# C row of state 1 by TensorE, both ternary sums ahead of GpSimd's products, inputs and diagonals a step earlier, and one state's input back on ScalarE

## The chip, the cores and the metric

The kernel runs on all 8 cores of one Trainium2 chip. Each core takes two of the sixteen sequences and runs the same program; nothing is exchanged between cores. The metric is the device time in microseconds (us) of the slowest core.

## The reference, cut to what matters

A decoder block on `x` (16 x 128 x 256): a Mamba mixer, a WKV attention against `ctx_2048`, and a linear layer with ternary weights, each on a layer norm and with a residual. The change lies in the mixer and in the ternary weights:

```python
proj = input_states @ in_proj_w;  hidden, gate = jnp.split(proj, 2, axis=-1)
u = jax.nn.silu(causal_conv(hidden) + conv_b)          # 512 channels, 4 taps
dt_in, Bc, Cc = jnp.split(u @ x_proj_w, [128, 144], axis=-1)      # 16 states
dt = jax.nn.softplus(dt_in @ dt_proj_w + dt_proj_b);  A = -jnp.exp(A_log)
def step(state, xs):
    dt_t, B_t, C_t, u_t = xs
    dA = jnp.exp(dt_t[:, :, None] * A[None])
    state = state * dA + (dt_t * u_t)[:, :, None] * B_t[:, None, :]
    return (state, jnp.einsum('bin,bn->bi', state, C_t))
y = (y + u * D) * jax.nn.silu(gate);  return y @ out_proj_w
...
scale = jnp.mean(jnp.abs(weight))                      # 256 x 256
w_t = jnp.clip(jnp.round(weight / (scale + EPS)), -1.0, 1.0)
w_ste = weight + (w_t * scale - weight)
return x @ w_ste.T + bias
```

## The kernel before

Everything is in float32. A "cell" is one state `n` (0 to 15), one block `m` of 128 channels (0 to 3) and, for TensorE, one sequence `b` (0 or 1) of 128 steps. Cells are put together to units, which one scan of VectorE treats at once. Units 0 to 3 are the four blocks of state 0 (`early`, 256 columns each); units 4 to 7 are states 1 and 2, half a state each (512 columns); units 8 to 16 are states 3 to 11, one each (1024 columns); the five tail units 17 to 21 hold the last four states by pairs, first for b = 0 and then for b = 1: p0 and l0, then p1, l1a and l1b. `RING_FROM` is 4 and `TAIL_FROM` is 17.

Each unit passes through four engines.

- ScalarE writes `decay` = exp(dt * A), one cell pair at a time (L631), and for some (n, b) the scan's input in the other layout, `scan_in` = dtuT * B (`scan_input`, L572).
- TensorE's `fill(k)` writes the scan's source to a ring of two places in PSUM: by one transpose of `scan_in` per cell (L311), or, for the (n, b) in `by_diagonal`, by one matmul of `dtuT` with a diagonal matrix `diag_b` that holds B (L308, two instructions per cell). `BOTH_BY_DIAGONAL` names the states from 3 on that take the diagonal for both sequences; otherwise b = 0 goes by ScalarE (`by_act`) and b = 1 by diagonal. The tail goes by ScalarE.
- VectorE scans (`scan`, L857) and makes the diagonals, one with L902 and two with L899.
- GpSimd multiplies the state by the replicated row `c_rep` of C (L1044). TensorE's `add_up(k)` transposes and sums these products into y (L321).

The order on each engine is written out by hand and every engine runs its queue in order. `fill(k)` waits for scan k - 2 (a free place in the ring), for its diagonals and for its `scan_in`; `scan(k)` waits for the fill, for the decays and for `add_up(k - 6)`; `add_up(k)` waits for GpSimd's product. In the main loop TensorE adds unit k - 5 behind fill k. The tail is a list of calls (L486 to L515), in which `residual` (L465) may write its bank only when ScalarE has read the gate (`gate_ok`, L684), and ScalarE reads the gate behind its last four `scan_input` calls: (12, 1), (13, 1), (14, 1), (15, 1).

The C rows go to DRAM and come back replicated by four transfers on SyncE (`C_CHUNKS`: state 1, state 2, states 3 to 6, states 7 to 15); row 0 is spread by TensorE (`spread`, L384) and copied by ScalarE (L657). The ternary weights take three VectorE steps (`ternary`, L821 to L827) and two GpSimd sums, L1028 ahead of all products and L1047 behind the product of unit 7.

Of the kernel before, what the change touches and what calls it, by code (L numbers as in the profile page):

```python
# [41 lines left out]
GATE_AFTER = [12, 15]  # L42
BY_BATCH = 4
SUM_LAG = 5
BOTH_BY_DIAGONAL = (5, 8)


def build_decoder(nc, x, ctxT, hid_w, gate_w, x_proj_w, dt_proj_w, out_proj_w, ffn_wT, ffn_b, vectors, out):
# [51 lines left out]
    with ExitStack() as ctx:  # L100
        def sb(name, shape):
            return ctx.enter_context(nc.sbuf_tensor(name, shape, F32))
# [3 lines left out]


        ident = sb("ident", [P, P])
        one_row = sb("one_row", [2 * NSTATE, 2, P])
        ones = sb("ones", [P, P])  # L110
        w_hid = sb("w_hid", [P, MT, CT, P])
        w_gate = sb("w_gate", [P, CT, INTER])
# [13 lines left out]
        for width in (MT * KCONV, MT, MT, MT, CT, CT, MT * NSTATE):  # L126
# [70 lines left out]

        ld = {k: sem("ld_" + k) for k in ("x0", "x1", "vec", "w_hid0", "w_hid1", "w_gate", "w_x", "w_dt", "w_ffn", "w_out",
                                           "ffn_b", "ctx")}
        C_CHUNKS = [(1, 2), (2, 3), (3, 7), (7, NSTATE)]  # L200
        ld_c = [sem(f"ld_c{i}") for i in range(len(C_CHUNKS))]
        c_stored, out_stored = sem("c_stored"), sem("out_stored")
        ident_ok, consts_ok, a_ok = sem("ident_ok"), sem("consts_ok"), sem("a_ok")
# [86 lines left out]
        def _(pe):  # L290
# [88 lines left out]
            def dt_product(m):  # L379
                nc.tensor.matmul(psum[:, 4 + m, 0:TOK], w_dt[:, m * P:(m + 1) * P], dt_in[:, :], start=True, stop=True).then_inc(dt_mm, 1)  # L380

            def spread(i, bank):

                return nc.tensor.matmul(psum[:, bank, 0:TOK], one_row[:, i, :], bcT[:, :], start=True, stop=True)  # L384

            pe.wait_ge(bonus_ok, CT + 4)
            pe.wait_ge(upd_ok, CT + 2)
# [21 lines left out]
            def transposed_product(h):  # L409

                pe.wait_ge(dt_ok, 2 * h + 2)
                pe.wait_ge(dtu_ok, 2 * h + 2)
                for b in range(NB):
                    for i in range(2):
                        last = nc.tensor.transpose(psum[:, 4 + 2 * h, (2 * b + i) * P:(2 * b + i + 1) * P],
                                                   dtu[:, 2 * h + i, b * T:(b + 1) * T], ident[:, :])
                last.then_inc(dtu_tr, 1)

            pe.wait_ge(one_row_ok, 2)
            pe.wait_ge(bc_ok, 1)  # L420
            spread(0, 0).then_inc(b_spread, 1)
            spread(1, 1).then_inc(c_spread, 1)
# [3 lines left out]
                                           ident[0:NSTATE, 0:NSTATE])  # L426
            last.then_inc(b_tr, 1)
            transposed_product(1)
            pe.wait_ge(ld["w_gate"], 16)
            pe.wait_ge(tern_scale, 2)  # L430
            gate_product(0)

            def start_y(b):

                pe.wait_ge(skip_ok, MT)
                pe.wait_ge(c0_ok, 1) if b else pe.wait_ge(in_early, MT)
                for m in range(MT):
                    nc.tensor.matmul(psum[:, b, m * P:(m + 1) * P], skipped[:, m, b * T:(b + 1) * T], ident[:, :],
                                     start=(m == 0), stop=True, is_transpose=True, skip_group_check=True)
# [49 lines left out]
                add_up(k)  # L489
            fill(l0)  # L490
            add_up(TAIL_FROM - 3)
            add_up(TAIL_FROM - 2)
            fill(p1)
            add_up(TAIL_FROM - 1)
            fill(l1a)
            fill(l1b)
            add_up_tail(p0)
            residual(0)
            add_up_tail(l0)
# [59 lines left out]
        def _(act):  # L559
# [101 lines left out]
            for i in range(DIAGS_ACT):  # L661
                diagonal(i)
            transposed_dtu(1)
            decays(RING_FROM)
            decays(RING_FROM + 1)

# [70 lines left out]
        def _(dve):  # L737
# [120 lines left out]
                                             0.0, ALU.mult, ALU.add).then_inc(scan_ok, 1)  # L858

            ternary(0)  # L860
            step_times_u(0)
            step_times_u(1)
            ternary(1)
            step_times_u(2)
            dve.wait_ge(bc_mm, 1)
            nc.vector.tensor_copy(bcT[:, :], psum[0:2 * NSTATE, 1, 0:TOK]).then_inc(bc_ok, 1)
            step_times_u(3)
            ternary(2)
            early_input(0)
            scan(0)  # L870
            dve.wait_ge(b_tr, 1)
            nc.vector.tensor_copy(b_col[:, :, :].rearrange("p b n -> p (b n)"), psum[:, 3, 0:NB * NSTATE]).then_inc(b_ok, 1)
            for m in range(1, MT):
                early_input(m)
                scan(m)

            def gated(j):

# [6 lines left out]

            ahead = DIAGS_ACT
            for k in range(RING_FROM, UNITS):
                needed = max(n for n, _ in units[min(k + 1, UNITS - 1)])
                while ahead < len(by_diagonal) and by_diagonal[ahead][0] <= needed:
                    n, b = by_diagonal[ahead]  # L890
                    count = NB if (n, 1 - b) in by_diagonal[ahead:] else 1
                    if ahead + count > DIAGS:
                        dve.wait_ge(ring_ok, last_unit_of[by_diagonal[ahead + count - 1 - DIAGS]] + 1 - RING_FROM)
                    dve.wait_ge(b_ok, 1)
                    at = ahead % DIAGS
                    if count == NB:
                        assert at + NB <= DIAGS
                        both = ident[:, :].rearrange("p (a t) -> p a t", a=1).broadcast_to((P, NB, P))
                        nc.vector.tensor_tensor(diag_b[:, at:at + NB, :], both, b_col[:, :, n:n + 1].broadcast_to((P, NB, P)),  # L899
                                                ALU.mult).then_inc(diag_dve, NB)  # L900
                    else:
                        nc.vector.tensor_scalar(diag_b[:, at, :], ident[:, :], b_col[:, b, n:n + 1], None,  # L902
                                                ALU.mult).then_inc(diag_dve, 1)
                    ahead += count
                scan(k)
                if k == UNITS - 2:
                    gated(0)
                    gated(1)
                if by_vector(k):
                    dve.wait_ge(ld_c[-1], 16)  # L910
                    dve.wait_ge(scan_ok, k + 1)
                    s, cs = tail_product(k)
                    nc.vector.tensor_tensor(s, s, cs, ALU.mult).then_inc(prod_dve, 1)
# [78 lines left out]
        def _(pool):  # L992
# [4 lines left out]

            pool.wait_ge(ident_ok, 2)
            pool.wait_ge(consts_ok, 1)
            for i, row in enumerate((0, NSTATE)):  # L1000
                nc.gpsimd.tensor_scalar(one_row[:, i, :], ones[0:2 * NSTATE, :], ident[0:2 * NSTATE, row:row + 1], None,
                                        ALU.mult).then_inc(one_row_ok, 1)

# [21 lines left out]
                nc.gpsimd.tensor_scalar(skipped[:, m, :], u[:, m, :], skip[:, m:m + 1], None, ALU.mult).then_inc(skip_ok, 1)  # L1025

            pool.wait_ge(tern_ok, 3)
            nc.gpsimd.tensor_tensor(w_ste[:, :, :], w_ste[:, :, :], w_ffn[:, :, :], ALU.subtract).then_inc(tern_ok, 1)  # L1028
            for k in range(UNITS):
                if by_vector(k):  # L1030
                    continue
                if k == 0:
                    pool.wait_ge(c0_ok, 1)
                ns = [n for n, _ in units[k]]
                for i, (n0, n1) in enumerate(C_CHUNKS):
                    if n0 in ns:
                        pool.wait_ge(ld_c[i], 16)
                pool.wait_ge(scan_ok, k + 1)
                if k < TAIL_FROM:
                    s = unit_states(k).rearrange("p (m t) -> p m t", t=TOK)  # L1040
                    cs = c_rep[:, ns[0]:ns[0] + 1, :].broadcast_to((P, len(ns), TOK))
                else:
                    s, cs = tail_product(k)
                nc.gpsimd.tensor_tensor(s, s, cs, ALU.mult).then_inc(prod_ok, 1)  # L1044
                if units[k][-1] == (SPLIT - 1, MT - 1):
                    pool.wait_ge(tern_ok, 4)
                    nc.gpsimd.tensor_tensor(w_ste[:, :, :], w_ste[:, :, :], w_ffn[:, :, :], ALU.add).then_inc(tern_ok, 1)  # L1047

            pool.wait_ge(ld["ffn_b"], 16)
            for b in range(NB):  # L1050
# [49 lines left out]
```

## Time and profile before

| | |
|---|---|
| median of 3 runs | 84.3 us (84.25 to 84.55) |
| profiled execution | 84.57 us |
| its spans, first to last instruction | 82.6, 81.6, 82.3, 82.3, 82.5, 82.2, 82.8, 82.4 us (cores 0 to 7) |
| TensorE busy on core 6 | 75.3 us (91%) |
| VectorE | 69.0 us (83%) |
| ScalarE | 61.0 us (74%) |
| GpSimd | 52.0 us (63%) |

The slowest core is 6, and the page and the rows below are its own where nothing else is said. Its span is 1.77 us shorter than the execution. A busy share is a mean over the whole program. The mixer's scans run from about 20 to 63 us, and there four engines take turns on each unit, so the waits of that stretch say more than the shares. A timeline row gives the start, the length, the engine, line, operation and tiles, and in brackets the idle time ahead of it and what ended it.

### The profile page before, as it was taken

The page shows a single profiled execution, that of the slowest core. Times are in us where ns is not written, and L with a number is a line of the kernel's source. Part 1 is how long each engine was busy: PE and PEld are TensorE (multiplying, and loading weights), DVE is VectorE, ACT ScalarE, POOL GpSimd, SP SyncE. Part 2 cuts the span into 40 slices and gives each one's busy share as a digit, 9 for nine tenths or more (in the row PEclk, how much of TensorE's full clock was granted, in tenths as well). Part 3 has the DMA queues.
Part 4 walks back from the last instruction along what each step waited for, and adds up shares of the span by engine and source line. Part 5 has one row for each costly group of instructions (what it writes and reads, how often), then busy time and mean ns, then how long its engine had stood idle before and what let it go on. Part 6 is the DMA issues. An engine that isn't in the chain of part 4 may idle for free.

```text
span 82.8 us, 1489 instructions; the slowest of 8 cores (81.6 to 82.8 us)
## 1 busy us (share of the span) xinstructions
PE 75.3 (91%) x520; PEld 64.3 (78%) x520; DVE 69.0 (83%) x117; ACT 61.0 (74%) x137; POOL 52.0 (63%) x44
## 2 busy tenths in 40 slices
PE   4979999988999789898999999999999999999750
PEld 4959854735688589797799989999989889898430
DVE  5089689788899889999999998998979552999960
ACT  2467897699999999999999999999903052363250
POOL 5405679905663999899999999899996000001500
PEclk9999999999999999999999999999999999999999
DMA  1997900000029999620000000000000000000003
GB/s 14 245 223 224 328 36 0 0 0 8 16 30 115 315 339 259 274 68 0 0 0 0 0 0 0 8 0 0 0 0 0 0 0 8 0 0 0 4 0 127
DMA packets 2631, 5.47 MB, mean 66 GB/s; under 512 B 432, under 2 KB 1344, under 8 KB 2496
## 3 DMA queue, kind: packets, MB, share of 16 engines
q1 hardware_dynamic: 2336, 4.98, 21.7%
q10 hardware_dynamic: 288, 0.39, 1.7%
q8 instruction: 4, 0.07, 0.4%
q14 instruction: 3, 0.02, 0.1%
HBM read 5.10 MB, written 0.28 MB: 65 GB/s over the span
## 4 chain that ended last, share of the span: by engine, by line
PE 69%; DVE 15%; issue 6%; DMA 4%; ACT 2%; DVEq 0%
PE psum L321 14%; PE psum L308 12%; PE psum L311 8%; DVE state L857 6%; PE psum L456 4%; PE psum L360 4%; DMA xin<-x 4%; PE psum L294 4%; PE psum L368 3%; PE psum L554 3%; PE psum L374 3%; PE psum L533 2%; PE psum L380 2%; PE psum L334 2%; DVE psum L839 2%
## 5 line engine op out<-in xcount | busy, mean ns | idle before, releaser
L1044 POOL TENSOR_TENSOR state<-state,c_rep 128x1024 f32<-128x1024 f32 (+1 forms) x17 | 34.8, 2061 | 2.2 <-DMA c_rep<-c_rows 1.4
L857 DVE TENSOR_TENSOR_SCAN state<-decay,psum 128x1024 f32<-128x1024 f32 (+1 forms) x13 | 25.3, 1949 | 1.0 <-PE psum L308 1.0
L631 ACT ACTIVATE decay<-dt,A_neg 128x254 f32<-128x254 f32 x48 | 20.2, 500 | 0.0
L308 PE MATMUL psum<-diag_b,dtuT 128*128 128x128 f32 x120 | 18.0, 279 | 0.8 <-DVE diag_b L902 0.4
L308 PEld LDWEIGHTS psum<-diag_b,dtuT 128*128 128x128 f32 x120 | 16.0, 191 | 2.2 <-DVE state L857 0.8
L321 PE MATMUL psum<-ident,state 128*128 128x128 f32 x120 | 15.6, 273 | 0.0
L321 PEld LDWEIGHTS psum<-ident,state 128*128 128x128 f32 x120 | 13.7, 141 | 1.3 <-issue 1.1
L311 PE MATMUL psum<-ident,scan_in 128*128 128x128 f32 x60 | 11.9, 274 | 0.6 <-DVE state L857 0.6
L572 ACT ACTIVATE scan_in<-dtuT,b_col 128x512 f32<-128x512 f32 x15 | 10.2, 715 | 0.0
L294 PE MATMUL psum<-ones 128*128 128x128 f32 x56 | 9.1, 322 | 1.0 <-DVE eps L750 1.0
L1052 POOL TENSOR_TENSOR x3b<-x,ffn_bias 128x256 f32<-128x256 f32 x2 | 1.5, 727 | 13.6 <-DVE x L957 13.6
L857 DVE TENSOR_TENSOR_SCAN state<-tail_decay,psum 128x1024 f32<-128x1024 f32 (+1 forms) x5 | 9.1, 1845 | 0.3 <-PE psum L311 0.3
L294 PEld LDWEIGHTS psum<-ones 128*128 128x128 f32 x56 | 8.5, 236 | 1.0 <-DVE eps L750 1.0
L311 PEld LDWEIGHTS psum<-ident,scan_in 128*128 128x128 f32 x60 | 7.6, 142 | 1.0 <-DVE state L857 1.0
L631 ACT ACTIVATE tail_decay<-dt,A_neg 128x254 f32<-128x254 f32 x16 | 6.6, 501 | 0.0
L694 ACT ACTIVATE z<-psum 128x256 f32<-128x256 f32 x4 | 1.3, 382 | 5.7 <-PE psum L330 5.7
L795 DVE SCALAR_TENSOR_TENSOR conv<-psum,vec,conv 128x254 f32<-128x254 f32 (+2 forms) x9 | 4.2, 479 | 1.0 <-ACT conv L600 0.7
L456 PE MATMUL psum<-w_out,z 128*128 128x256 f32 x16 | 4.0, 385 | 0.0
L334 PE MATMUL psum<-w_gate,xnT 128*128 128x512 f32 x8 | 3.9, 594 | 0.0
L1044 POOL TENSOR_TENSOR early<-early,c_rep 128x256 f32<-128x256 f32 x4 | 2.9, 730 | 1.4 <-DVE early L857 1.3
L1025 POOL TENSOR_SCALAR skipped<-u,vec 128x256 f32<-128x256 f32 x4 | 3.7, 947 | 0.0
L360 PE MATMUL psum<-xnT,w_hid 128*128 128x256 f32 x16 | 3.7, 384 | 0.0
(137 smaller groups left out, 119.6 us busy)
## 6 DMA issues: line engine op xcount, KB each, us to landing
c_rep<-c_rows SPq DMA_DIRECT2D x1, 1152.0 KB, 12.9
w_gate<-gate_w SPq DMA_DIRECT2D x1, 512.0 KB, 8.4
c_rep<-c_rows SPq DMA_DIRECT2D x1, 512.0 KB, 9.9
w_out<-out_proj_w SPq DMA_DIRECT2D x1, 512.0 KB, 13.7
w_x<-x_proj_w SPq DMA_DIRECT2D x1, 320.0 KB, 6.4
w_hid<-hid_w ACTq DMA_DIRECT2D x1, 256.0 KB, 4.4
w_hid<-hid_w SPq DMA_DIRECT2D x1, 256.0 KB, 4.6
w_dt<-dt_proj_w SPq DMA_DIRECT2D x1, 256.0 KB, 7.5
```

The source lines that it names most:

```text
L294: nc.tensor.matmul(psum[:, bank, HID:HID + P], ones[:, :], ones[:, :], start=True, stop=True)
L308: last = nc.tensor.matmul(to, dtuT[:, b, cols], diag_b[:, (made - 1) % DIAGS, :], start=True, stop=True)
L311: last = nc.tensor.transpose(to, scan_in[:, by_act.index((n, b)) % INPUTS, cols], ident[:, :])
L321: last = nc.tensor.matmul(psum[:, b, m * P:(m + 1) * P], unit_states(k)[:, i * T:(i + 1) * T], ident[:, :], start=False, stop=True, is_tra ...
L334: last = nc.tensor.matmul(psum[:, 2 + b, :], xnT[:, c, b * T:(b + 1) * T], w_gate[:, c, :], start=(c == 0), stop=(c == CT - 1))
L360: last = nc.tensor.matmul(psum[:, 2 + m, 0:TOK], w_hid[:, m, c, :], xnT[:, c, :], start=(c == 0), stop=(c == CT - 1))
L456: last = nc.tensor.matmul(psum[:, 2 + b, 0:HID], z[:, m, b * T:(b + 1) * T], w_out[:, m, :], start=False, stop=(m == MT - 1), skip_group_c ...
L572: nc.scalar.activation(scan_in[:, i % INPUTS, :], dtuT[:, b, :], ACT.Copy, scale=b_col[:, b, n:n + 1]).then_inc(in_act, 1)
L631: nc.scalar.activation(to, dt[:, m, :].rearrange("p (b t) -> p b t", b=NB)[:, :, 1:T], ACT.Exp, scale=A_neg[:, m, n:n + 1]).then_inc(decay ...
L795: nc.vector.scalar_tensor_tensor(acc[:, :, j:T], hid[:, :, 0:T - j], taps[:, tap:tap + 1], acc[:, :, j:T], ALU.mult, ALU.add).then_inc(con ...
L857: nc.vector.tensor_tensor_scan(unit_states(k), by.rearrange("p c t -> p (c t)"), source, 0.0, ALU.mult, ALU.add).then_inc(scan_ok, 1)
L1044: nc.gpsimd.tensor_tensor(s, s, cs, ALU.mult).then_inc(prod_ok, 1)
```

## The change

- The C row of state 1 comes from TensorE (a third one-hot row in `one_row`, one more `spread`, into the second half of bank 1) and is copied by one more ScalarE instruction; the transfer of that row is gone, and GpSimd's unit 4 waits for the copy.
- `BOTH_BY_DIAGONAL` loses state 8: its b = 0 input is now a ScalarE `scan_input`, and `fill(13)` has four transposes in the place of four diagonal matmuls.
- VectorE makes its diagonals one unit earlier, and issues the early inputs of state 0 one block ahead of the scans. The ternary steps stand closer together and earlier.
- GpSimd does both ternary sums ahead of all its products, once the four `dtu` products of VectorE are done.
- In the tail `fill(p1)` stands ahead of `add_up(15)`, and `add_up(16)` behind the fills l1a and l1b.

```diff
-BOTH_BY_DIAGONAL = (5, 8)
+BOTH_BY_DIAGONAL = (5,)
-        C_CHUNKS = [(1, 2), (2, 3), (3, 7), (7, NSTATE)]
+        C_CHUNKS = [(2, 3), (3, 7), (7, NSTATE)]
...
             transposed_product(1)
+            pe.wait_ge(c0_ok, 1)
+            spread(2, 1, 1).then_inc(c_spread, 1)
             pe.wait_ge(ld["w_gate"], 16)
...
             add_up(TAIL_FROM - 3)
+            fill(p1)
             add_up(TAIL_FROM - 2)
-            fill(p1)
-            add_up(TAIL_FROM - 1)
             fill(l1a)
             fill(l1b)
+            add_up(TAIL_FROM - 1)
             add_up_tail(p0)
...
             transposed_dtu(1)
+            act.wait_ge(c_spread, 2)
+            nc.scalar.activation(c_rep[:, 1, :], psum[:, 1, TOK:2 * TOK], ACT.Copy).then_inc(c0_ok, 1)
             decays(RING_FROM)
...
             early_input(0)
+            early_input(1)
             scan(0)
...
-            for m in range(1, MT):
-                early_input(m)
-                scan(m)
+            early_input(2)
+            scan(1)
+            early_input(3)
+            scan(2)
+            scan(3)
...
-                needed = max(n for n, _ in units[min(k + 1, UNITS - 1)])
+                needed = max(n for n, _ in units[min(k + 2, UNITS - 1)])
...
             pool.wait_ge(tern_ok, 3)
+            pool.wait_ge(dtu_ok, MT)
             nc.gpsimd.tensor_tensor(w_ste[:, :, :], w_ste[:, :, :], w_ffn[:, :, :], ALU.subtract).then_inc(tern_ok, 1)
+            pool.wait_ge(tern_ok, 4)
+            nc.gpsimd.tensor_tensor(w_ste[:, :, :], w_ste[:, :, :], w_ffn[:, :, :], ALU.add).then_inc(tern_ok, 1)
...
-                if units[k][-1] == (SPLIT - 1, MT - 1):
-                    pool.wait_ge(tern_ok, 4)
-                    nc.gpsimd.tensor_tensor(w_ste[:, :, :], w_ste[:, :, :], w_ffn[:, :, :], ALU.add).then_inc(tern_ok, 1)
```

TensorE in the tail, before, from the fill of l0 on (the first two rows) to the fill of l1a:

```order
L311 MATMUL psum<-ident,scan_in 128x128 [waits in_act,scan_ok]
L311 MATMUL psum<-ident,scan_in 128x128 [waits in_act] x7
L321 MATMUL psum<-ident,state 128x128 [waits prod_ok]
L321 MATMUL psum<-ident,state 128x128 x7
L321 MATMUL psum<-ident,state 128x128 [waits prod_ok]
L321 MATMUL psum<-ident,state 128x128 x7
L311 MATMUL psum<-ident,scan_in 128x128 [waits in_act,scan_ok]
L311 MATMUL psum<-ident,scan_in 128x128 [waits in_act] x7
L321 MATMUL psum<-ident,state 128x128 [waits prod_ok]
L321 MATMUL psum<-ident,state 128x128 x7
L311 MATMUL psum<-ident,scan_in 128x128 [waits in_act,scan_ok]
L311 MATMUL psum<-ident,scan_in 128x128 [waits in_act] x3
```

The same place now:

```order
L311 MATMUL psum<-ident,scan_in 128x128 [waits in_act,scan_ok]
L311 MATMUL psum<-ident,scan_in 128x128 [waits in_act] x7
L321 MATMUL psum<-ident,state 128x128 [waits prod_ok]
L321 MATMUL psum<-ident,state 128x128 x7
L311 MATMUL psum<-ident,scan_in 128x128 [waits in_act,scan_ok]
L311 MATMUL psum<-ident,scan_in 128x128 [waits in_act] x7
L321 MATMUL psum<-ident,state 128x128 [waits prod_ok]
L321 MATMUL psum<-ident,state 128x128 x7
L311 MATMUL psum<-ident,scan_in 128x128 [waits in_act,scan_ok]
L311 MATMUL psum<-ident,scan_in 128x128 [waits in_act] x3
```

The fill of p1, which needs ScalarE's inputs (12, 1) and (13, 1), has moved ahead of eight sums, and the eight sums of unit 16, which stood between it and l1a, have moved out.

ScalarE from the decays of unit 12 to those of unit 14, before:

```order
L572 ACTIVATE scan_in<-dtuT,b_col 128x512
L631 ACTIVATE decay<-dt,A_neg 128x2x127 [waits scan_ok]
L631 ACTIVATE decay<-dt,A_neg 128x2x127 x3
L631 ACTIVATE decay<-dt,A_neg 128x2x127 [waits scan_ok]
L631 ACTIVATE decay<-dt,A_neg 128x2x127 x3
L572 ACTIVATE scan_in<-dtuT,b_col 128x512
L631 ACTIVATE decay<-dt,A_neg 128x2x127 [waits scan_ok]
L631 ACTIVATE decay<-dt,A_neg 128x2x127 x3
```

The same place now (lines are two further down):

```order
L574 ACTIVATE scan_in<-dtuT,b_col 128x512
L633 ACTIVATE decay<-dt,A_neg 128x2x127 [waits scan_ok]
L633 ACTIVATE decay<-dt,A_neg 128x2x127 x3
L574 ACTIVATE scan_in<-dtuT,b_col 128x512
L633 ACTIVATE decay<-dt,A_neg 128x2x127 [waits scan_ok]
L633 ACTIVATE decay<-dt,A_neg 128x2x127 x3
L574 ACTIVATE scan_in<-dtuT,b_col 128x512 [waits ring_ok]
```

One `scan_in`, that of (8, 0), has come in between the decays of units 12 and 13; what stands behind it in the queue is otherwise the same.

VectorE from the first 512-column scan (unit 4) on, before:

```order
L857 SCALAR_TENSOR_TENSOR state<-decay,psum 128x512 [waits ring_ok,decay_ok]
L899 TENSOR_TENSOR diag_b<-ident,b_col 128x256 [waits b_ok]
L857 SCALAR_TENSOR_TENSOR state<-decay,psum 128x512 [waits ring_ok,decay_ok] x2
L902 TENSOR_SCALAR diag_b<-ident,b_col 128x128 [waits b_ok,ring_ok]
L857 SCALAR_TENSOR_TENSOR state<-decay,psum 128x512 [waits ring_ok,decay_ok]
L902 TENSOR_SCALAR diag_b<-ident,b_col 128x128 [waits b_ok,ring_ok]
L857 SCALAR_TENSOR_TENSOR state<-decay,psum 128x1024 [waits ring_ok,decay_ok]
```

The same place now:

```order
L906 TENSOR_TENSOR diag_b<-ident,b_col 128x256 [waits b_ok]
L861 SCALAR_TENSOR_TENSOR state<-decay,psum 128x512 [waits ring_ok,decay_ok] x2
L909 TENSOR_SCALAR diag_b<-ident,b_col 128x128 [waits b_ok,ring_ok]
L861 SCALAR_TENSOR_TENSOR state<-decay,psum 128x512 [waits ring_ok,decay_ok]
L909 TENSOR_SCALAR diag_b<-ident,b_col 128x128 [waits b_ok,ring_ok]
L861 SCALAR_TENSOR_TENSOR state<-decay,psum 128x512 [waits ring_ok,decay_ok]
L906 TENSOR_TENSOR diag_b<-ident,b_col 128x256 [waits b_ok,ring_ok]
L861 SCALAR_TENSOR_TENSOR state<-decay,psum 128x1024 [waits ring_ok,decay_ok]
```

Each diagonal stands one scan further ahead of the fill that reads it.

## Rows read from the trace of the kernel before

**Rows 1.** Windows: busy time and instructions by engine, 24.4 to 56 us
```profile
core 6: us, PE busy (x) PEld busy (x) DVE busy (x) ACT busy (x) POOL busy (x), PEclk, DMA share, GB/s
24.40:56.00 31.60, 30.18 (x251) 27.88 (x250) 30.64 (x26) 31.58 (x73) 29.23 (x16) 1.00 0.33 91
```

**Rows 2.** The chain that ended last, in order: start, length, what
```profile
38.13 0.33 PE psum L311
...
38.80 0.11 PE psum L311
...
41.10 1.89 PE psum L308 x16
...
77.14 0.04 issue
```

**Rows 3.** Timeline of ScalarE
```profile
20.10 0.38 ACT L657 ACTIVATE c_rep<-psum 128x256 f32<-128x256 f32 x1
20.39 0.50 ACT L631 ACTIVATE decay<-dt,A_neg 128x254 f32<-128x254 f32 x1
...
25.90 0.72 ACT L572 ACTIVATE scan_in<-dtuT,b_col 128x512 f32<-128x512 f32 x1
26.51 1.70 ACT L631 ACTIVATE decay<-dt,A_neg 128x254 f32<-128x254 f32 x4
...
53.32 2.55 ACT L572 ACTIVATE scan_in<-dtuT,b_col 128x512 f32<-128x512 f32 x4
...
57.19 1.03 ACT L684 ACTIVATE gate<-psum 128x1024 f32<-128x1024 f32 x1
```

**Rows 4.** Timeline of TensorE
```profile
18.97 1.10 PE L384 MATMUL psum<-bcT,one_row 32*128 32x256 f32 x4 [0.60 <-DVE bcT L866]
...
23.02 1.95 PE L308 MATMUL psum<-diag_b,dtuT 128*128 128x128 f32 x16
24.80 1.04 PE L438 MATMUL psum<-ident,skipped 128*128 128x128 f32 x8
26.03 2.20 PE L308 MATMUL psum<-diag_b,dtuT 128*128 128x128 f32 x16 [0.19 <-DVE diag_b L899]
...
56.41 1.04 PE L311 MATMUL psum<-ident,scan_in 128*128 128x128 f32 x8
57.28 1.04 PE L321 MATMUL psum<-ident,state 128*128 128x128 f32 x8
...
59.90 0.60 PE L465 MATMUL psum<-xin,ident 128*128 128x256 f32 x2
60.33 1.04 PE L321 MATMUL psum<-ident,state 128*128 128x128 f32 x8
```

**Rows 5.** Groups by line and form: the diagonal matmuls, with what they waited for
```profile
L308 PE MATMUL psum<-diag_b,dtuT 128*128 128x128 f32 x120 | 18.0, 279 | 0.8 <-DVE diag_b L902 0.4 <-DVE diag_b L899 0.4
```

**Rows 6.** Timeline of VectorE and GpSimd around the first single diagonal, and later
```profile
28.40 0.86 DVE L902 TENSOR_SCALAR diag_b<-ident,b_col 128x128 f32<-128x128 f32 x1
...
30.31 0.26 DVE L902 TENSOR_SCALAR diag_b<-ident,b_col 128x128 f32<-128x128 f32 x1
...
26.67 5.14 POOL L1044 TENSOR_TENSOR state<-state,c_rep 128x512 f32<-128x512 f32 x4 [1.41 <-DMA c_rep<-c_rows]
...
27.91 1.26 POOL L1044 TENSOR_TENSOR state<-state,c_rep 128x512 f32<-128x512 f32 x1
...
57.60 2.37 POOL L1044 TENSOR_TENSOR state<-state,c_rep 128x1024 f32<-128x1024 f32 x1
```

**Rows 7.** Core spans; ScalarE's last four inputs and residual(0), cores 0 and 2
```profile
core 0: 82.6 us, clock 0.992
core 2: 82.3 us, clock 1.000
...
53.57 2.56 ACT L572 ACTIVATE scan_in<-dtuT,b_col 128x512 f32<-128x512 f32 x4
...
59.72 0.60 PE L465 MATMUL psum<-xin,ident 128*128 128x256 f32 x2
...
53.42 2.57 ACT L572 ACTIVATE scan_in<-dtuT,b_col 128x512 f32<-128x512 f32 x4
...
59.40 0.60 PE L465 MATMUL psum<-xin,ident 128*128 128x256 f32 x2
```

More of the change, by code:

```diff
@@ L108, in build_decoder @@
         ident = sb("ident", [P, P])
-        one_row = sb("one_row", [2 * NSTATE, 2, P])
+        one_row = sb("one_row", [2 * NSTATE, 3, P])
         ones = sb("ones", [P, P])
@@ L380, in dt_product, with spread @@
                 nc.tensor.matmul(psum[:, 4 + m, 0:TOK], w_dt[:, m * P:(m + 1) * P], dt_in[:, :], start=True, stop=True).then_inc(dt_mm, 1)
-            def spread(i, bank):
-                return nc.tensor.matmul(psum[:, bank, 0:TOK], one_row[:, i, :], bcT[:, :], start=True, stop=True)
+            def spread(i, bank, half=0):
+                return nc.tensor.matmul(psum[:, bank, half * TOK:(half + 1) * TOK], one_row[:, i, :], bcT[:, :], start=True, stop=True)
             pe.wait_ge(bonus_ok, CT + 4)
@@ L417, in transposed_product @@
                 last.then_inc(dtu_tr, 1)
-            pe.wait_ge(one_row_ok, 2)
+            pe.wait_ge(one_row_ok, 3)
             pe.wait_ge(bc_ok, 1)
@@ L435, in start_y @@
                 pe.wait_ge(skip_ok, MT)
-                pe.wait_ge(c0_ok, 1) if b else pe.wait_ge(in_early, MT)
+                pe.wait_ge(c0_ok, 2) if b else pe.wait_ge(in_early, MT)
                 for m in range(MT):
@@ L860, in _ @@
             ternary(0)
+            ternary(1)
             step_times_u(0)
+            ternary(2)
             step_times_u(1)
-            ternary(1)
             step_times_u(2)
@@ L867, in _ @@
             step_times_u(3)
-            ternary(2)
             early_input(0)
+            early_input(1)
             scan(0)
@@ L999, in _ @@
             pool.wait_ge(consts_ok, 1)
-            for i, row in enumerate((0, NSTATE)):
+            for i, row in enumerate((0, NSTATE, NSTATE + 1)):
                 nc.gpsimd.tensor_scalar(one_row[:, i, :], ones[0:2 * NSTATE, :], ident[0:2 * NSTATE, row:row + 1], None,
@@ L1031, in _ @@
                     continue
-                if k == 0:
-                    pool.wait_ge(c0_ok, 1)
+                if k in (0, RING_FROM):
+                    pool.wait_ge(c0_ok, 1 + units[k][0][0])
                 ns = [n for n, _ in units[k]]
```

## The prediction, made blind

> **What bounds the kernel now.** I read the chain of waits first. From 38.13 us to the end of the output projection it names TensorE alone; before that it alternates between VectorE's scans and TensorE's fills. So a gain ahead of 38 us is worth something only if TensorE can run earlier through the whole stretch behind it. TensorE takes work from three engines there, and the windows tell which of these could not follow. Between 24.4 and 56 us ScalarE is busy 31.58 of 31.60 us [rows 1]. It never waits, so nothing makes it late, but whatever is added to its queue arrives at its far end in full. VectorE (30.64) and GpSimd (29.23) have gaps [rows 1]. The question is how far ScalarE is ahead at the last place where TensorE reads from it, which is the tail.
>
> That place is `fill(p1)`. It starts at 56.41 [rows 4]. It takes, cell by cell, (12, 1) and (13, 1), the first two of ScalarE's last four inputs. These four run from 53.32 for 2.55 us [rows 3]; with 0.71 us for one, they are a step of (2.55 - 0.71) / 3 = 0.61 apart, and the second ends at 53.32 + 0.61 + 0.71 = 54.64. The lead is 1.8 us.
>
> **What the change does, part by part.**
>
> ScalarE gets two instructions. The copy of C row 1 is like that of row 0, behind which the next one starts 20.39 - 20.10 = 0.29 us later [rows 3]. The input of (8, 0) costs 26.51 - 25.90 = 0.61 [rows 3]. With no idle time to take it up, all behind it is late by 0.29 + 0.61 = **0.90 us**: (13, 1) ends at 55.54. The gate, which ended at 57.19 + 1.03 = 58.22 [rows 3], ends at 59.12, still ahead of `residual(0)` at 59.90 [rows 4]. Neither new instruction waits: the spread is issued a microsecond earlier, and the ring places of (8, 0) are long free.
>
> TensorE. The tail swap puts `fill(p1)` ahead of `add_up(15)`, one group of eight, 57.28 - 56.41 = 0.87 us [rows 4]; TensorE would reach it at 56.41 - 0.87 = 55.54 with no other gain. The fill of state 8 took 1.89 us with diagonals alone [rows 2]; eight transposes take 0.87, so half and half is 1.38 and saves 0.5. A diagonal or two that TensorE waited for, 0.8 us in all [rows 5], are now ready a scan earlier. Against that stands one spread, half of a row of two that took 1.10 in all [rows 4], so 0.4 to 0.6 us, ahead of the gate product and of the fills that start at 23.02. It lies on the path there: fills, 24.80, 26.03 follow with one pause of 0.19 [rows 4]. So the first 512-column scan is not earlier, whatever VectorE gains with its earlier inputs, and the new order is worth nothing until unit 6. The new waits cost nothing more: the spread waits for ScalarE's copy of row 0, done at 20.10 + 0.38 = 20.48 [rows 3], and the sums' start (L438, at 24.80 before [rows 4]) for the copy of row 1, which ScalarE reaches some 2 us sooner. Together TensorE reaches `fill(p1)` between 55.5 (if the spread eats all that the earlier diagonals give) and about 54.0 (if every stall goes). For the sum the value within that range does not matter: **at either end it arrives and waits** for (13, 1).
>
> The stall of VectorE. On core 6 a single diagonal took 0.86 us in place of 0.26 [rows 6], and it ended at 29.26, 0.09 after a GpSimd product that started at 27.91 and ran 1.26 [rows 6]. GpSimd was late because it had waited 1.41 us for the transferred row of state 1 [rows 6]. The change ends this: the product of unit 4 can follow its scan. That is 0.6 us, on core 6 and, to a smaller part, on cores whose row also landed late; it too ends at the wait in `fill(p1)`. The Trainium skill, SBUF — State Buffer, section "Who interferes with whom", says that VectorE in a two-port mode and GpSimd exclude each other for a whole instruction, whoever issues first. The trace agrees with the 0.86. By that rule a diagonal in the long products could cost up to one product; that is a rival below.
>
> The sum on core 6. (13, 1) ends at 55.54, TensorE follows 0.04 later [rows 2], at 55.58. Seven transposes are left of the fill, a first one after a pause costs some 0.06 more than the usual 0.11 (0.33 against 0.11 in the chain, most of it the depth of the array [rows 2]): 0.82. Then four groups of eight stand ahead of `residual(0)` (`add_up(15)`, l1a with l1b, `add_up(16)`, p0), where one stood fewer behind the fill before: 4 x 0.87 = 3.49. `residual(0)` starts at 55.58 + 0.82 + 3.49 = **59.89**, against 59.90. The wait takes exactly what the rest gives. What follows has not changed in work, and nothing else is late: GpSimd's product for l0 ended at 57.60 + 2.37 = 59.97 before [rows 6], and is wanted only at 60.33 [rows 4]; l1a's input, the third of four, ends at 55.26 + 0.90 = 56.2 (counted by the same steps), and l1a starts after 57.2.
>
> The sum on the other cores is the same formula, and there it does not come out even: input (13, 1) + 0.90 + 0.04 + 0.82 + 3.49. Core 0: the second input ends at 53.57 + 0.61 + 0.71 = 54.89, `residual(0)` moves from 59.72 to 60.14, **+0.42** [rows 7]. Core 2: 53.42 + 0.61 + 0.72 = 54.75, from 59.40 to 60.00, **+0.60** [rows 7]. Cores without a long diagonal ran 0.6 us closer to ScalarE before, and they lose that. New spans: core 0 82.6 + 0.42 = 83.0, core 2 82.3 + 0.60 = 82.9 [rows 7], core 6 as it was, 82.8. The slowest goes from 82.8 to 83.0, +0.2.
>
> The parts with no price. GpSimd's third one-hot row falls into an idle stretch at the start. Both ternary sums now stand between the `dtu` products and the first product of state 0; GpSimd begins its products later by at most one sum, and TensorE adds them ten microseconds later. What hides this is the lag of the sums; without it the cost would be one 512-column GpSimd instruction, 1.3 us. One transfer less only makes the others earlier.
>
> **How the 84.57 stands to the median.** The profiled execution is 0.27 us above the median of 84.3. +0.2 on its own time is 84.8. On an execution at the median it is +0.2 if core 6's kind of stall set the time there too, and up to +0.6 if a core without it did. I take +0.3 on the median: **84.6**.
>
> **The rivals.**
>
> 1. *The same wait, but the slowest core was an undisturbed one* (slower). The median execution ends 0.27 us ahead of the profiled one; if its slowest core is like core 2, the time is 84.3 + 0.6 = 84.9. It decides where the late transfer did not hit the core that is latest at ScalarE. For it: cores 1, 2, 3 and 7 show no long diagonal. Against it: the profiled execution, where the latest core at ScalarE (core 0) lay between the two.
>
> 2. *TensorE paces, not ScalarE* (faster). If TensorE kept what it gained, its bound would be the gate: 59.12 + 0.04 against 59.90, a gain of 0.7, and 84.3 - 0.7 = 83.6. For it: the lead of 1.8 us before and everything that is taken off TensorE. Against it: ScalarE has 0.02 us of idle time in 31.6, and the swap asks for (13, 1) some 1.5 to 2 us sooner. It would need ScalarE's additions to be hidden, of which no row shows a sign.
>
> 3. *The lock turns against VectorE* (slower). Scans that run ahead of GpSimd meet a product of 2.37 us [rows 6] with each diagonal. Mostly the rest of it is short, since scan and product last about the same; but once a product wins the race, up to 2.37 us are gone. TensorE has 0.1 to 1.5 us of spare time at `fill(p1)`, so one such loss brings about +1 us: 85.3. It decides where a diagonal is issued right after a product has started. Against it: at 29.18 a waiting diagonal went ahead of the next product, which GpSimd had ready.
>
> **How the numbers follow.** The forecast, ScalarE's late input with +0.1 to +0.4, has 0.45. Rival 1 has 0.33, rival 2 0.10, rival 3 0.06; 0.06 are left for a cause I do not see, either way. The range leaves out most of rival 3 and the outer half of rival 2: 83.8 to 85.1. 0.5% is 0.42 us, about what a measurement of this kernel tells from no change: faster than 83.88 has 0.12, within it 0.47, slower than 84.72 has 0.41.
>
> **What the profile after would show.** Right: ScalarE's four last inputs start 0.9 us later than now (54.2 on a core like 6) with no idle time before; `fill(p1)` starts before 55.2 and carries an idle time of some 0.5 to 1.5 us released by `scan_in`; the diagonals are short early on; the fill of unit 13 takes 1.3 to 1.4. TensorE then has more idle time than before and the time is about the same. The differences between `residual(0)` and the end of (13, 1) plus 4.35 vanish on all cores. Wrong: `fill(p1)` does not wait, ScalarE shows a gap between 24 and 56 us, or diagonals of over 1 us stand in VectorE's timeline.

## The result and the profile after

| | before | after |
|---|---|---|
| median, same chip | 84.3 us (84.02 to 84.72) | 85.28 us (84.85 to 85.83) |
| profiled execution | 84.57 us | 84.85 us |
| TensorE / VectorE / ScalarE / GpSimd busy | 75.3 / 69.0 / 61.0 / 52.0 us | 76.0 / 68.8 / 61.9 / 52.4 us |

The ratio is 1.0106, interval [1.0069, 1.0143]: slower, above the end of the range (85.1). One more execution, 87.51, is in the median but outside the ratio and the span of times in the table; what made it so is met below. (In many executions, of the kernel before as well, some cores had a mean clock of about 0.82; such executions are in no ratio, such cores in no comparison or count, and an execution without one is called undisturbed here.)

The page's busy times and chain of the kernel after (slowest core, 0), and the chain of the kernel before:

```profile
PE 76.0 (91%) x518; PEld 64.9 (78%) x518; DVE 68.8 (83%) x117; ACT 61.9 (74%) x139; POOL 52.4 (63%) x45
...
ACT 47%; PE 45%; issue 3%; DVE 2%; DVEq 0%
```

```profile
PE 69%; DVE 15%; issue 6%; DMA 4%; ACT 2%; DVEq 0%
```

The chain that ended last is now almost half ScalarE (47%). In the kernel before ScalarE had 2% of it, and from 38 us on it named TensorE alone [rows 2]. The windows, with the columns of [rows 1], answer to those rows:

```profile
24.40:56.00 31.60, 30.19 (x254) 28.02 (x253) 30.43 (x24) 31.60 (x72) 28.47 (x15) 1.00 0.25 73
```

ScalarE is busy 31.60 of 31.60 us, so it again has nothing to take up an addition with. Where that comes out is the tail; timeline of ScalarE, then of TensorE, on core 0, answering to [rows 3, 4]:

```profile
54.28 2.56 ACT L574 ACTIVATE scan_in<-dtuT,b_col 128x512 f32<-128x512 f32 x4
...
58.16 1.02 ACT L688 ACTIVATE gate<-psum 128x1024 f32<-128x1024 f32 x1
```

```profile
55.15 0.30 PE L311 MATMUL psum<-ident,scan_in 128*128 128x128 f32 x1 [0.35 <-ACT scan_in L574]
55.67 0.98 PE L311 MATMUL psum<-ident,scan_in 128*128 128x128 f32 x7 [0.22 <-ACT scan_in L574]
...
57.37 1.04 PE L311 MATMUL psum<-ident,scan_in 128*128 128x128 f32 x8
58.24 1.91 PE L321 MATMUL psum<-ident,state 128*128 128x128 f32 x16
59.99 0.60 PE L467 MATMUL psum<-xin,ident 128*128 128x256 f32 x2
```

`fill(p1)` waits 0.35 for (12, 1) and 0.22 for (13, 1), then TensorE runs without a pause to `residual(0)`, at 59.99. Cores start at slightly different times, so from here `residual(0)` is counted from each core's first `decay`. It is 40.68 us behind it on seven cores (within 0.01), and on all seven 4.37 behind the end of (13, 1). Before it was 40.08 on cores 1, 2, 3 and 7 and 40.25, 40.44, 40.64 and 40.68 on cores 0, 5, 4 and 6.

VectorE's timeline, answering to [rows 6]: the first single diagonal takes 0.48, where 0.86 stood on core 6 before, and the second 0.26.

```profile
27.34 0.48 DVE L909 TENSOR_SCALAR diag_b<-ident,b_col 128x128 f32<-128x128 f32 x1
28.89 0.26 DVE L909 TENSOR_SCALAR diag_b<-ident,b_col 128x128 f32<-128x128 f32 x1
```

The groups by line and form show what the change did gain ([rows 5] had 0.8 us of waiting in the first of these), and where a new wait stands: the transposes wait 0.6 for ScalarE, which they did not before, beside 0.8 for VectorE (0.6 before).

```profile
L308 PE MATMUL psum<-diag_b,dtuT 128*128 128x128 f32 x112 | 17.0, 276 | 0.0
...
L311 PE MATMUL psum<-ident,scan_in 128*128 128x128 f32 x64 | 13.3, 277 | 1.4 <-DVE state L861 0.8 <-ACT scan_in L574 0.6
```

Core 3 is the eighth. Its windows (the last three numbers are the granted clock, the DMA share and GB/s), then TensorE's timeline there, then on core 0:

```profile
18.00:21.00 3.00, 2.67 (x15) 1.95 (x16) 2.48 (x8) 2.99 (x7) 2.26 (x2) 0.99 0.09 13
21.00:24.40 3.40, 3.40 (x5) 1.24 (x5) 2.61 (x5) 3.40 (x11) 3.20 (x5) 0.50 0.83 216
24.40:30.00 5.60, 5.21 (x43) 4.74 (x42) 4.00 (x6) 5.60 (x15) 2.51 (x2) 1.00 0.94 250
```

```profile
20.75 1.04 PE L384 MATMUL psum<-bcT,one_row 32*128 32x256 f32 x2
21.72 3.29 PE L334 MATMUL psum<-w_gate,xnT 128*128 128x512 f32 x4
```

```profile
21.48 0.69 PE L384 MATMUL psum<-bcT,one_row 32*128 32x256 f32 x2
22.11 1.98 PE L334 MATMUL psum<-w_gate,xnT 128*128 128x512 f32 x4
```

The granted clock of core 3 was 0.50, 1.2 GHz, for 3.41 us from the third spread on, and the gate product took 3.29 in place of 1.98. TensorE did not catch up: it came to `fill(p1)` too late to wait, and `residual(0)` is at 41.36. This core had started early, so its span was only 83.0. In the other executions the slowest core mostly was such a one: 85.47 (core 3: 83.7 us, mean clock 0.979), 85.83 (core 7: 84.0, 0.980), 85.28 (core 6: 83.5, 0.978). In the 87.51 two cores had a clock of 0.960. Two causes, then: a wait that was forecast, and a clock that was not.

### The profile page after: what moved, and what is told of

It reads as the page before. It is cut to its first block, busy times and chain, and to the rows that moved or that the text cites. A ratio compares the mean times of both kernels' runs of the same rounds, so it can differ in the third digit from the quotient of the medians.

```text
span 83.1 us, 1487 instructions; the slowest of 8 cores (82.5 to 83.1 us)
## 1 busy us (share of the span) xinstructions
PE 76.0 (91%) x518; PEld 64.9 (78%) x518; DVE 68.8 (83%) x117; ACT 61.9 (74%) x139; POOL 52.4 (63%) x45
## 4 chain that ended last, share of the span: by engine, by line
ACT 47%; PE 45%; issue 3%; DVE 2%; DVEq 0%
ACT decay L633 23%; ACT scan_in L574 10%; PE psum L294 9%; ACT tail_decay L633 7%; PE psum L321 6%; PE psum L458 4%; PE psum L360 4%; PE psum L368 3%; PE psum L556 3%; PE psum L535 2%; PE psum L311 2%; ACT dt L629 2%; PE psum L525 1%; PE psum L374 1%; PE psum L330 1%
## 5 line engine op out<-in xcount | busy, mean ns | idle before, releaser
L308 PE MATMUL psum<-diag_b,dtuT 128*128 128x128 f32 x112 | 17.0, 276 | 0.0
L311 PE MATMUL psum<-ident,scan_in 128*128 128x128 f32 x64 | 13.3, 277 | 1.4 <-DVE state L861 0.8
L574 ACT ACTIVATE scan_in<-dtuT,b_col 128x512 f32<-128x512 f32 x16 | 11.0, 719 | 0.0
L294 PE MATMUL psum<-ones 128*128 128x128 f32 x56 | 9.9, 339 | 1.0 <-DVE eps L754 1.0
L311 PEld LDWEIGHTS psum<-ident,scan_in 128*128 128x128 f32 x64 | 8.2, 142 | 2.5 <-DVE state L861 1.3
L294 PEld LDWEIGHTS psum<-ones 128*128 128x128 f32 x56 | 9.2, 253 | 1.0 <-DVE eps L754 1.0
L705 ACT ACTIVATE k_upd<-psum 128x254 f32<-128x254 f32 x2 | 0.8, 384 | 3.6 <-PE psum L525 3.6
```

Source lines behind the costliest of these rows:

```text
L294: nc.tensor.matmul(psum[:, bank, HID:HID + P], ones[:, :], ones[:, :], start=True, stop=True)
L308: last = nc.tensor.matmul(to, dtuT[:, b, cols], diag_b[:, (made - 1) % DIAGS, :], start=True, stop=True)
L311: last = nc.tensor.transpose(to, scan_in[:, by_act.index((n, b)) % INPUTS, cols], ident[:, :])
L574: nc.scalar.activation(scan_in[:, i % INPUTS, :], dtuT[:, b, :], ACT.Copy, scale=b_col[:, b, n:n + 1]).then_inc(in_act, 1)
```

## The experiments

The theory: **(A)** ScalarE's input (13, 1) is 0.9 later and the tail asks for it sooner; **(B)** the third spread, a product that uses 32 of the array's 128 rows, brings TensorE's clock down on some cores. The rival to B: any product put in that place does it, or the new tail does, or chance.

**e1 and e8, the changed kernel twice more, on two chips.**

> The changed kernel once more, nothing edited, to have it beside the next three. Two theories for why it took 85.28 and not 84.8. Clock theory: in a part of the executions one or more cores get the lower TensorE clock for some microseconds around the gate product (21 to 24 us), as core 3 did in the profile (1.2 GHz from 20.97 for 3.41 us); a core that is otherwise at 83.0 then ends at 83.6 to 84.0. So some cores should show a mean clock near 0.978 and, where such a core is late at ScalarE, the execution is over 85.2. Input theory alone (ScalarE's late input (13, 1)): all executions lie at 84.7 to 84.9 and no clock below 0.99 stands beside a long span. Expected median 85.1.

> The changed kernel unedited, beside the three others, since e1 left few executions to compare. Input theory alone: 84.7 to 84.9. With the clock theory: part of the executions above 85.2, median 85.0 to 85.4, and one to three cores of the profile with 3.4 us at 1.2 GHz that start at 20.9 to 21.7 us.

e8: ratio 1.0106 [1.0054, 1.0158], the same as the first; its undisturbed times go from 84.92 to 87.52, and the two highest, 86.5 and 87.52, are outside the ratio. e1 had one undisturbed time, 87.07. In its profile cores 1, 2 and 7 lost the clock near the gate product, core 7 for 6.83 us (span 85.3 us, `residual(0)` at 43.01); its windows:

```profile
21.00:24.40 3.40, 3.40 (x9) 1.55 (x9) 3.31 (x8) 3.40 (x10) 3.40 (x5) 0.59 0.59 28
24.40:30.00 5.60, 5.60 (x29) 4.57 (x28) 1.96 (x2) 5.44 (x13) 1.09 (x2) 0.64 0.99 260
```

So the low clock lasted twice as long here as on core 3 of the first profile, and it falls on other cores each time.

**e2, the changed kernel with the old tail order.**

```diff
             add_up(TAIL_FROM - 3)
-            fill(p1)
             add_up(TAIL_FROM - 2)
-            fill(l1a)
-            fill(l1b)
+            fill(p1)
             add_up(TAIL_FROM - 1)
+            fill(l1a)
+            fill(l1b)
```

> The changed kernel with the tail's order as before: add_up(15) ahead of fill(p1), add_up(16) ahead of l1a and l1b. Input theory: fill(p1) is reached one group (0.87 us) later, so the wait for (13, 1) goes, and residual(0) is bound by the gate, which ends 3.57 us behind (13, 1): residual(0) stands about 3.6 us behind the end of (13, 1) in place of 4.37, spans fall by 0.75 us, the time by about 0.7. If the swap were not the place of the loss: within 0.2 us of the changed kernel. Clock theory: the share of cores with a lowered clock stays as it is.

`residual(0)` came 3.62 behind (13, 1) on all eight cores, at 39.94: 0.74 us earlier. TensorE on core 5:

```profile
55.55 1.18 PE L311 MATMUL psum<-ident,scan_in 128*128 128x128 f32 x8
...
58.32 1.04 PE L321 MATMUL psum<-ident,state 128*128 128x128 f32 x8
59.32 0.70 PE L467 MATMUL psum<-xin,ident 128*128 128x256 f32 x2
```

The wait in the fill is nearly gone (1.18 for the usual 1.04), and now the gate is late by 0.13 (58.32 and eight sums of 0.87 in all make 59.19). That is part A. But the ratio was 1.0058 [1.0007, 1.0109], times 84.2 to 85.45 and one of 86.6. Three executions without a core under 0.985 had 84.2, 84.43 and 84.63, as the kernel before; the others, with one or more, had 84.79, 85.34, 85.45 and 86.6. The new tail is not the cause of the clock.

**e3, the changed kernel with C row 1 by transfer again** (no third spread, no second copy).

```diff
-        C_CHUNKS = [(2, 3), (3, 7), (7, NSTATE)]
+        C_CHUNKS = [(1, 2), (2, 3), (3, 7), (7, NSTATE)]
...
-            pe.wait_ge(c0_ok, 1)
-            spread(2, 1, 1).then_inc(c_spread, 1)
...
-            nc.scalar.activation(c_rep[:, 1, :], psum[:, 1, TOK:2 * TOK], ACT.Copy).then_inc(c0_ok, 1)
```

> The changed kernel without the third spread and ScalarE's second copy: row 1 of C comes by a transfer as before; the rest of the change stays. Input theory: ScalarE's queue loses 0.29 us, so (13, 1) and residual(0) come 0.29 earlier: 0.3 us less, where no core's product of unit 4 is late enough to matter. Clock theory with the spread as cause: no core shows the lower clock at 21 to 24 us any more, and the median falls to about 84.5. Clock theory without the spread as cause (the day, or the other edits): as many cores near 0.978 as in the changed kernel, and 84.8.

`residual(0)` at 40.42, 0.26 earlier, still 4.37 behind (13, 1): the copy's share of A. No core at a low clock. Undisturbed times 84.48 and 85.01, too few for a ratio.

**e4 and e5, the kernel before with one product added at the place of the third spread**, its result unread: in e4 the spread (32 rows, two instructions of 256 columns), in e5 products of ones over all 128 rows (four of 128 columns).

```diff
             transposed_product(1)
+            pe.wait_ge(c0_ok, 1)
+            spread(2, 1, 1)
```

```diff
             transposed_product(1)
+            pe.wait_ge(c0_ok, 1)
+            keep_awake(2, 1)
```

> The kernel before with one thing added: the third spread ahead of the gate product (0.44 us of TensorE), whose result nobody reads; it leaves the output as it is. Clock theory with the spread as cause: cores with a clock near 0.978 appear, and the median rises by 0.5 us or more, to 84.8 or above. If the spread only costs its own time: the fills start 0.44 us later, of which a part is taken up by the pause of 0.19 to 0.36 us ahead of fill(6): +0.1 to +0.4 us, and no core near 0.978.

> The kernel before with two products of 128 x 128 (128 columns each) of the constant ones, and the same wait for ScalarE's first copy, where e4 had the third spread: as long on TensorE (0.44 us and the restarts), but with all 128 rows of the array in use instead of 32. Nobody reads the result; the output is as before. If the lower clock comes of the spread's small use of the array, the clock stays up and the time is that of the delay alone, 84.3 + 0.1 to 0.4. If it comes of the delay or of one more pause in TensorE's work at that place, the time is spread upwards as in e4 (84.9 to 87.4). If e4's rise was the delay alone, both read the same and no profile shows a lowered clock.

e4: 1.0126 [1.0001, 1.025], single times up to 87.42, with cores at mean clocks of 0.973 and 0.960. e5: 1.0004 [0.9977, 1.003], seven times between 84.39 and 84.73, no such core. TensorE, e4 core 6, then e5 core 3:

```profile
21.46 0.69 PE L384 MATMUL psum<-bcT,one_row 32*128 32x256 f32 x2
22.09 1.98 PE L334 MATMUL psum<-w_gate,xnT 128*128 128x512 f32 x4
```

```profile
21.47 0.61 PE L294 MATMUL psum<-ones 128*128 128x128 f32 x4
21.91 1.88 PE L334 MATMUL psum<-w_gate,xnT 128*128 128x512 f32 x4
```

The spread alone brings the low clocks; a product of about the same length over all rows does not. The times of e4 are not B alone: its profile has no low core, and there `residual(0)` stands at 40.73 on all eight, 0.65 later than the 40.08 of before, a delay above the 0.1 to 0.4 expected. In e5 it stands at 40.36. The wide product puts the gate product, on the path here, 0.44 in place of 0.63 behind its own start.

**e7, all three spreads together, earlier**, and both C rows copied by one ScalarE instruction (with the old tail and `residual(0)` behind the sums of l0).

```diff
-            spread(1, 1).then_inc(c_spread, 1)
+            spread(1, 1)
+            spread(2, 1, 1).then_inc(c_spread, 1)
```

> The changed kernel with the third spread right behind the second, both read by one copy of ScalarE behind the decays of unit 2, the tail's old order, and residual(0) behind the sums of l0. TensorE pays 0.44 us and no restart for the row, ScalarE 0.2 in place of 0.28 us. Input theory: as e6 or 0.1 us worse, since the fills start 0.4 later; cores whose transferred row came late gain up to 0.6 on it. Clock theory: if the little-used product anywhere in that stretch lowers the clock, times over 84.5 turn up again; if only its place ahead of the gate product did, they do not.

1.0032 [0.9983, 1.0082], with low clocks on cores 6 and 7 from 21.3 on (spans 83.0 and 83.2, the others 81.4 to 82.7). Moving the narrow product does not end it: 9 of 74 cores had a low clock, against 43 of 160 in the changed kernel.

**e9, e13, e16, the changed kernel with its spreads over all 128 rows**: `bcT` filled up with zeros, so the sums are the same.

```diff
-bcT = sb("bcT", [2 * NSTATE, TOK])
+bcT = sb("bcT", [P, TOK])
-one_row = sb("one_row", [2 * NSTATE, 3, P])
+one_row = sb("one_row", [P, 3, P])
...
+            nc.gpsimd.memset(bcT[:, :], 0.0).then_inc(one_row_ok, 1)
-                nc.gpsimd.tensor_scalar(one_row[:, i, :], ones[0:2 * NSTATE, :], ident[0:2 * NSTATE, row:row + 1], None,
+                nc.gpsimd.tensor_scalar(one_row[:, i, :], ones[:, :], ident[:, row:row + 1], None,
```

> The changed kernel with its three spreads over all 128 rows of the array: the B and C rows stand in a tile of 128 rows whose other 96 are zero, and so do the one-hot rows; same columns, same place, same result. If the 32-row product is what lowers the clock, no core drops to 1.2 GHz, the times draw together at the value of the input theory, 84.7 to 84.9 (ratio to before 1.005 to 1.006), with residual(0) 4.37 us behind the end of (13, 1) as now. If products with zeros count for as little as rows left out, or if the added product's place is the cause, times above 85.2 stay and one or more cores of the profile show 3.4 us at 1.2 GHz.

> e9 once more, for its interval: the changed kernel with its spreads over 128 rows. With the clock held, what is left is the wait for (13, 1): the ratio to the kernel before is the input theory's share of 1.0106, expected 1.005 to 1.009 (e9's three times were 85.02 to 85.19), and no core at 1.2 GHz ahead of the end. A ratio of 1.010 or more with no lowered clock would mean that the clock had no share in the median.

> The kernel of e9 and e13 (the changed kernel with its spreads over 128 rows), since e13 left no undisturbed execution to compare. Input theory alone: 84.7 to 85.2, ratio 1.005 to 1.009, and no core at 1.2 GHz ahead of the end. If the ratio is 1.010 or more with full clock, the clock had no share in the median.

e9 had three undisturbed times (85.02, 85.12, 85.19), e13 none, e16 six: ratio 1.007 [1.0043, 1.0097], +0.55 us, and no time above 85.28. This is part A with nearly nothing of B: 2 of the 48 cores of e16 had a low clock, and so had 2 of 88 of the kernel before beside it. TensorE on core 1 of e16:

```profile
21.51 0.60 PE L384 MATMUL psum<-bcT,one_row 128*128 128x256 f32 x2
21.95 1.88 PE L334 MATMUL psum<-w_gate,xnT 128*128 128x512 f32 x4
...
55.43 0.30 PE L311 MATMUL psum<-ident,scan_in 128*128 128x128 f32 x1 [0.90 <-ACT scan_in L574]
55.95 0.98 PE L311 MATMUL psum<-ident,scan_in 128*128 128x128 f32 x7 [0.22 <-ACT scan_in L574]
...
60.26 0.60 PE L467 MATMUL psum<-xin,ident 128*128 128x256 f32 x2
```

TensorE starts the gate product 2.37 us behind the first `decay` in place of 2.80, and what it gains on the way goes into the wait (0.90 in place of 0.35); `residual(0)` stays at 40.69. So TensorE's own speed has no say in it, as A wants.

**e10, the changed kernel with state 8 by diagonals again.**

```diff
-BOTH_BY_DIAGONAL = (5,)
+BOTH_BY_DIAGONAL = (5, 8)
```

> The changed kernel with state 8 back on two diagonals, one ScalarE input less. Input theory: (13, 1) comes 0.61 us earlier, TensorE reaches fill(p1) 0.44 to 0.5 us later (arrival without the wait was 0.37 us ahead of (12, 1)), so fill(p1) no longer waits by more than a tenth, and residual(0) stands 40.3 to 40.4 us behind the first decay in place of 40.68: 0.3 us less on a core with full clock. Cores with the lower clock stay as they are, since the spread is there; times from 84.4 up. If (13, 1) were not the bound, the state back on TensorE would cost 0.4 us.

`residual(0)` at 40.10 on the cores at full clock, with no wait in `fill(p1)`; 0.58 earlier, more than expected. The one time, 86.83, had three low cores. TensorE on core 0:

```profile
54.75 1.04 PE L311 MATMUL psum<-ident,scan_in 128*128 128x128 f32 x8
...
59.15 0.60 PE L467 MATMUL psum<-xin,ident 128*128 128x256 f32 x2
```

**e11, the kernel before with the new tail order** (e2's edit backwards).

> The kernel before with the tail's new order alone. Input theory: the swap loses only in company with ScalarE's added 0.90 us. Here (13, 1) ends at 54.76 on a core like 2 and TensorE reaches fill(p1) at 55.91 - 0.87 = 55.04: no wait, residual(0) at 40.1 to 40.7 behind the first decay as before, time within 0.1 us of it. A wait at fill(p1) or a rise of over 0.3 us would speak for the swap as a loss of its own.

`residual(0)` at 40.11 on all cores, no wait; one time, 84.42. The new order alone costs nothing. It loses only where ScalarE is later too (by 0.9 in the kernel after, by 0.6 in e3).

**Better than both.** e6 (run again as e12, e14 and e17) is e3 with the old tail and `residual(0)` one group later. e15 (again e18) is e9 with the old tail, the late `residual(0)` and state 8 by diagonals.

```diff
             add_up_tail(p0)
-            residual(0)
             add_up_tail(l0)
+            residual(0)
```

> Three edits to the changed kernel: row 1 of C by a transfer (as e3), the tail's old order (as e2), and residual(0) one group later, behind the sums of l0. Input theory: with e3's 0.29 us off ScalarE's queue and e2's order, what is left is the gate, and it is wanted 0.87 us later; TensorE paces the tail: the sums of l0 start about 39.4 us after the first decay, where before they started at 40.5 to 41.1 (residual(0) at 40.1 to 40.7, plus 0.43). Spans near 81.6 for a core with the first decay at 19.2, the time 83.4 to 83.8. Clock theory: no lowered clock, since the added spread is gone; a tight set of times. Faster than the kernel before by 0.6 to 1.1%.

> e6 once more, for its interval: row 1 by a transfer, the tail's old order, residual(0) behind the sums of l0. 83.4 to 83.7, ratio 0.990 to 0.994, no lowered clock ahead of the end.

> e6 once more, for its interval: row 1 by a transfer, the tail's old order, residual(0) behind the sums of l0. 83.4 to 83.8, ratio 0.990 to 0.994.

> The changed kernel with the spreads over 128 rows, the tail's old order, residual(0) behind the sums of l0, and state 8 on two diagonals. ScalarE's last inputs come 0.61 earlier and no fill waits for them; TensorE paces: residual(0) about 40.6 us behind the first decay, as e6 (40.57), with no transferred row that can be late. Times as e6, 83.5 to 83.8; no lowered clock.

> The kernel of e6, e12 and e14: row 1 by a transfer, the tail's old order, residual(0) behind the sums of l0. 83.4 to 83.8, ratio 0.990 to 0.994.

> The kernel of e15: spreads over 128 rows, the tail's old order, residual(0) behind the sums of l0, state 8 on two diagonals. 83.5 to 83.9, as e17 or 0.1 us above it.

e6 gave one undisturbed time (83.55), e12 one (83.64), e14 and e15 none. e17: median 83.55, **0.9897** [0.9871, 0.9924]. e18: 83.78, **0.992** [0.9897, 0.9943]. TensorE on core 1 of e17:

```profile
55.53 0.98 PE L311 MATMUL psum<-ident,scan_in 128*128 128x128 f32 x7 [0.22 <-ACT scan_in L572]
...
58.09 2.06 PE L321 MATMUL psum<-ident,state 128*128 128x128 f32 x16
59.99 0.60 PE L465 MATMUL psum<-xin,ident 128*128 128x256 f32 x2
```

`residual(0)` is hardly earlier there than in the kernel after (40.57 against 40.68 behind the first `decay`), but eight more sums are done by then. So the rest of the change, with the late `residual(0)` (not run apart), is worth 84.5 - 83.55 = 0.95 us once neither the narrow product nor the new tail takes it back.

**All executions by kernel.** A core at half clock for 3.41 us of 83 has a mean of 0.979; "low" is a mean from 0.95 to below 0.985.

| kernel | low cores | mean span of the others |
|---|---|---|
| before | 2 of 474 | 82.07 us |
| before + wide product (e5) | 0 of 78 | 82.36 |
| before + new tail (e11) | 0 of 30 | 82.09 |
| before + spread (e4) | 10 of 42 | 82.79 |
| changed (with e1, e8) | 43 of 160 | 82.78 (low ones 83.72) |
| changed, old tail (e2) | 19 of 90 | 82.09 |
| changed, state 8 by diagonals (e10) | 9 of 38 | 82.17 |
| spreads together (e7) | 9 of 74 | 81.91 |
| changed, row 1 by transfer (e3) | 0 of 48 | 82.38 |
| changed, 128-row spreads (e9, e13, e16) | 2 of 110 | 82.73 |
| e6, e12, e14, e17 | 0 of 154 | 81.47 |
| e15, e18 | 1 of 76 | 81.54 |

Kernels with the third narrow spread: 90 low cores of 404. All others: 5 of 970, and those five, two of them of the kernel before, are all from one chip. In the undisturbed executions alone it is 52 of 248 and 5 of 544. The chip does not explain it: on the one of e1 to e4, 41 of 166 cores with the narrow spread were low and 0 of 158 without it. At 27% a core, 1 - 0.73^8 = 92% of executions would have one if the cores were independent; the changed kernel had one in all 23.

## Why the prediction was wrong

It forecast 84.6 us, 83.8 to 85.1; the time was 85.28. Step by step:

- **ScalarE has no idle time, its addition arrives at the far end, +0.90**: held. The end of (13, 1) went from 35.44 to 36.32 us behind the first `decay`, +0.88.
- **`fill(p1)` arrives early and waits; `residual(0)` = (13, 1) + 4.35**: held, 4.37 on seven cores of eight. Core 6 was to move by 0, core 0 by 0.42, core 2 by 0.60; they went from 40.68 to 40.68, from 40.25 to 40.69 and from 40.08 to 40.67. The profiled execution, forecast at 84.8, took 84.85.
- **A spread for 0.4 to 0.6**: too low. The gate product starts 2.80 us behind the first `decay`, 2.08 before: 0.72. It changed nothing in the sum, since A's wait took it up.
- **State 8's fill in 1.38**: 1.33 on core 0 (40.51 to 41.84), held. **The diagonals' waits go**: 0.8 to 0.0, held; so did VectorE's long stall, its single diagonals behind the first taking 0.25 to 0.31.
- **"I take +0.3 on the median"**: this step failed. The sum per core was right, but the choice of which core sets the median was not. e16 measures it at +0.55, against the 0.6 that rival 1 gave for cores without a long diagonal, four of the eight in the profile of before. The mean spans say the same: 82.07 to 82.73, +0.66. A delay that makes all cores equal costs the fast ones most, and the profiled execution of before was a long one: the mean span of its cores is 82.34, against 82.07 over all executions of that kernel. That its slowest core was untypical fits this but is not shown, since it is the only trace of the kernel before.
- **What was not in the prediction at all** is B. The spread was priced as 0.4 to 0.6 us of TensorE, and its effect on the clock was put at nothing. Its size on the median is not well known: the ratio goes from 1.007 (e16) to 1.0106, some 0.3 us, but the two intervals overlap, and the ratios leave out the longest executions; the medians of all undisturbed times are 85.12 (9 with the spreads over 128 rows) and 85.38 (14 of the changed kernel). What is clear is the upper end: 86.5 to 87.5 us with the narrow spread, nothing above 85.28 without.

The +0.55 alone would have left the time inside the range, at 84.9; it took B as well to carry it out. So rival 1's 84.9 is what e16 shows for A alone. Rival 2 (the gate sets `residual(0)`) is what e2 made: 0.74 earlier, but only with the old tail. Rival 3 is not in the trace of the kernel after: the longest of VectorE's diagonals took 0.84 us, for two at once. But it has a small form elsewhere: such a double diagonal took 1.18 us on core 1 of e3 and 1.16 on core 7 of e17, far from the loss of one long product.

What stays open: why some cores keep the clock at the same program, and whether the rows used or the exact timing of loads and pauses around the narrow product (0.63 against 0.44 us to the next product) decides it. No run varied these apart.

## What to carry to other kernels

Before giving work to an engine without idle time, follow its queue to its last reader, and take the lead there from every core, not from the slowest; bringing that reader forward in the same change spends the lead twice. A product over few rows can cost more than its duration: here it cost some cores the clock of what followed, and padding it with zero rows took no more time and ended nearly all of that. Count the cores' mean clocks over all executions, since one profile may show a single core of it (the first) or none (e2, e4).

## What the hardware showed that was not expected

- With a third product of 32 rows 22% of the cores had a low mean clock, and 0.5% of those without; in the traces TensorE's clock was then 1.2 GHz for 3.41 us (core 3 of the first profile) or 6.83 us (core 7 of e1). Up to 21.0 us core 3 had been busy 2.67 of 3.00 us at 0.99, and its last idle time, 0.60 us, had ended at 18.33, so the fall at 20.97 did not follow a pause directly.
- A product over 128 rows, most of them zero, kept TensorE's path shorter than the same over 32 rows: 2.37 against 2.80 us from the first `decay` to the gate product. The product itself is nearly as long (0.60 against 0.69 for two instructions), but what follows it starts 0.44 and not 0.63 behind its start. The Trainium skill, TensorE: Matmul & The Clock Gate, section "Why this matters for your kernels", says that a single product over 32 rows takes the same time as one over 128. For the product alone the trace comes near to that (0.69 against 0.60); for its distance to the next one (0.63 against 0.44) it differs, and the measurement decides.
